# Zero products on TensorE in every head's slot of a softmax pass

**Profile.** The page is one execution under the profiler, slowest core; times in us unless marked ns, Lnnn a source line. Parts: engine busy times, 40 slices in busy tenths (PEclk is TensorE's granted clock), DMA queues, the critical chain, the costliest instruction groups (busy, mean ns, idle before and its releaser), DMA issues.

```text
span 194.8 us, 2976 instructions; the slowest of 8 cores (191.9 to 194.8 us)
## 1 busy us (share of the span) xinstructions
PE 171.7 (88%) x1065; PEld 117.7 (60%) x1065; DVE 114.4 (59%) x302; ACT 107.5 (55%) x203; POOL 48.6 (25%) x57
## 2 busy tenths in 40 slices
PE   7957999757459999998999999999899999998793
PEld 2413453244237454564999996688777675645692
DVE  0489986999992120048231415497857666372884
ACT  3129786687896666636645463447776565201530
POOL 4122681499923000001485302200000000021000
PEclk9995555555555556999999999999999999999999
DMA  6999700000001500036740000025200000000000
GB/s 172 265 220 308 263 8 0 2 2 3 2 0 22 221 3 0 0 131 261 150 97 0 0 0 3 3 63 126 54 3 0 0 3 0 0 3 2 0 0 27
DMA packets 4118, 11.78 MB, mean 60 GB/s; under 512 B 488, under 2 KB 1800, under 8 KB 3464
## 3 DMA queue, kind: packets, MB, share of 16 engines
q1 hardware_dynamic: 3816, 10.80, 19.8%
q10 hardware_dynamic: 288, 0.80, 1.4%
HBM read 9.09 MB, written 0.13 MB: 47 GB/s over the span
## 4 chain that ended last, share of the span: by engine, by line
PE 61%; DVE 18%; ACT 10%; issue 4%; DMA 2%; POOL 2%; DVEq 0%; POOLq 0%; ACTq 0%
PE ps L105 15%; PE ps L1101 7%; PE ps L1363 6%; PE ps L671 6%; ACT e1all L847 4%; PE ps L1340 4%; PE ps L583 4%; PE ps L633 4%; PE ps L547 3%; DMA first<-in_first 2%; DVE minv L985 2%; PE ps L1327 2%; DVE bst L1025 2%; PE ps L1328 1%; DVE e1all L1514 1%
## 5 line engine op out<-in xcount | busy, mean ns | idle before, releaser
L583 PE MATMUL ps<-K,Q 24*128 24x512 f32 x32 | 17.7, 672 | 7.9 <-ACT e1all L847 6.8
L847 ACT ACTIVATE e1all<-ps,minv 128x512 f32<-128x512 f32 x32 | 20.2, 692 | 6.3 <-DVE minv L985 6.1
L105 PE MATMUL ps<-XnTp,W1p 128*128 128x256 f32 x150 | 21.6, 288 | 0.3 <-ACT XnTp L1131 0.2
L1426 ACT ACTIVATE e1all<-e1all,mn 128x768 f32<-128x768 f32 x16 | 15.0, 937 | 11.5 <-DVE mn L1514 11.3
L1025 DVE BATCH_NORM_STATS2 bst<-e1all 128x6 f32<-128x512 f32 x32 | 20.5, 681 | 1.3 <-ACT e1all L847 1.1
L985 DVE TENSOR_REDUCE minv<-ps 128x2 f32<-128x1024 f32 x16 | 19.3, 1218 | 2.6 <-PE ps L583 2.6
L116 PE MATMUL ps<-zeros 128*128 128x512 bf16 x75 | 19.6, 410 | 1.2 <-DVE zeros L945 1.2
L105 PEld LDWEIGHTS ps<-XnTp,W1p 128*128 128x128 f32 x150 | 18.6, 189 | 1.4 <-ACT XnTp L1131 0.7
L1137 ACT ACTIVATE e1all<-ps,late 128x256 f32<-128x256 f32 x32 | 12.5, 472 | 9.9 <-PE ps L105 9.9
L583 PEld LDWEIGHTS ps<-K,Q 24*128 24x128 f32 x32 | 7.3, 291 | 16.2 <-ACT e1all L847 11.2
L437 POOL TENSOR_TENSOR W1p<-W1raw,W1p 128x512 fp32r<-128x512 f32 (+1 forms) x10 | 15.4, 1544 | 0.8
(11 more groups left out here) (221 smaller groups left out, 324.8 us busy)
## 6 DMA issues: line engine op xcount, KB each, us to landing
W1raw<-in_eW SPq DMA_DIRECT2D x2, 1024.0 KB, 16.1
W<-in_eW SPq DMA_DIRECT2D x2, 1024.0 KB, 13.3
W1raw<-in_up SPq DMA_DIRECT2D x1, 1152.0 KB, 5.2
e1all<-in_wod SPq DMA_DIRECT2D x1, 832.0 KB, 9.8
e2all<-in_wqkv SPq DMA_DIRECT2D x1, 768.0 KB, 10.4
Kc<-e2all SPq DMA_DIRECT2D x2, 384.0 KB, 4.5
keys<-in_keys ACTq DMA_DIRECT2D x1, 516.5 KB, 5.2
Kc<-Kc SPq DMA_DIRECT2D x1, 384.0 KB, 4.1
```

What stands on the lines that cost most here:

```text
L105: mm = nc.tensor.matmul(out, lhsT(i), rhs(j), start=(n == 0), stop=(n == len(PASSES) - 1))
L583: mm = nc.tensor.matmul(ps[:, 2 * (h % 2) + q, :], t["Q1"][base:base + ROWS, quad, q * P:(q + 1) * P], t["K1"][base:base + ROWS, quad, :], ...
L847: a = nc.scalar.activation(t["e1"][h % NE1ST][:, q, :], ps[:, 2 * (h % 2) + q, :], ACT.Exp, scale=-1.0, bias=t["minv"][h // GH][:, h % SID ...
```

**Timings so far.**

| what | value |
|---|---|
| time, median of 3 runs | 197.75 us (197.42 to 197.83) |
| profiled execution: its own time | 196.62 us |
| profiled execution: span of the slowest core (core 5) | 194.8 us |
| spans of the 8 cores | 191.9 to 194.8 us |
| mean granted TensorE clock, core 5 / the others | 0.842 / 0.857 to 0.867 |
| busy on core 5: TensorE, VectorE, ScalarE | 88%, 59%, 55% |

**Task.**

```python
scores = qk / math.sqrt(dk)
mean_sim = scores.mean(axis=(-2, -1))
max_sim = scores.max(axis=-1).mean(axis=-1)
probs = jax.nn.softmax(scores, axis=-1)
entropy_proxy = jnp.var(probs, axis=-1, ddof=1).mean(axis=-1)
feats = jnp.stack([mean_sim, max_sim, entropy_proxy], axis=-1)
hidden = jax.nn.gelu(_linear(feats, w1, b1), approximate=False)
hidden = jax.nn.gelu(_linear(hidden, w2, b2), approximate=False)
log_t = jnp.clip(_linear(hidden, w3, b3), LOG_T_MIN, LOG_T_MAX)
t = jnp.exp(log_t)[..., None]
attn_scores = qk / (2.0 * t)
attn = jax.nn.softmax(attn_scores, axis=-1)
...
out = jnp.einsum('bhqk,bhkd->bhqd', attn, V)
```

**Change tried.** In each of the 16 slots of the first pass's loop, as the last thing TensorE does in it, 2 to 7 zero products of 128 x 128 by 128 x 512 (bfloat16) are added, 67 in all. Their target is a PSUM bank free at that time (7, then 6, then 5, then 6 again). Three waits go with it, for copies out of those banks. Nothing else changes.

```diff
+WARM = (2, 4, 4, 2, 4, 2, 2, 4, 6, 6, 7, 5, 5, 5, 5, 4)
...
+    def warm(h):
+
+        if h == CT_STEP + 1:
+            pe.wait_ge(s["ct_out"], 1)
+        if h == V_STEP + 1:
+            pe.wait_ge(s["v_out"], 1)
+        if h == V_STEP + 3:
+            pe.wait_ge(s["k_whole"], QUADS - 1)
+        bank = 7 if h <= CT_STEP else 6 if h <= V_STEP or h > V_STEP + 2 else 5
+        keep_busy(nc, t, WARM[h], bank)
...
         if LAG <= h < H0 - 1:
             score2(h - LAG)
+        warm(h)
```

**Effect.** New time over old: 1.0326, so slower.

The changed kernel takes 202.95 us (median, 202.7 to 204.61) where the kernel before takes 197.58 us beside it: ratio 1.0326, 95% interval 1.0268 to 1.0384. It is slower by about 5.4 us. Ratios compare undisturbed executions alone, so they can differ from the quotient of two medians.

What follows compares the result with a forecast made beforehand. TensorE at 1.2 GHz and VectorE were taken to bound the kernel by turns. About 2.5 us in the first pass and 3 to 5 behind 60 us were put at about 6 us gained: 191.8 us, range 188.5 to 196.5.

Steps and rivals of the forecast that it cites:

- What bounds which stretch: From 16 to 77 us on the slowest core: TensorE at 1.2 GHz limits around 30 and from 60 us, VectorE around 50.
- VectorE's 2.58 us per head: Around 50 us, where VectorE was called the limit: one minimum of 1218 ns and two statistics of 681 ns per head.
- That the fill holds the clock, or wins it back within some 10 us since it leaves no gap: In the first pass: zero products keep TensorE at 2.4 GHz or regain it within some 10 us, leaving no gap at 1.2.
- The estimate that the fill fits in TensorE's idle time: In the first pass's slots: 67 zero products add 14 us at full clock, making TensorE busy 1.3 to 2.1 of 2.6 us.
- the way to the other side: Clock stays at 1.2 GHz through the pass; products take 29 us against some 17 idle; about 204 us; slower 0.14.
- The gain of 2.5 us in the first pass: First pass: VectorE bounds the slots, so only stretches limited by TensorE shrink, about 2.5 us in all.
- The gain behind 60 us: From 60 to 77 us: TensorE's work halves, ScalarE becomes the limit; 5 us on core 5, 3 to 4 on others.

**Why the prediction was wrong.**

The main cause: all eight cores lose TensorE's 2.4 GHz clock during slots 8 to 15, and at 1.2 GHz the zero products make TensorE the limit of each slot. The scores of heads 14 and 15 start 4.25 us apart on the slowest core in place of 2.42, and heads 8 to 15 (from the variances of heads 0 to 7 to those of heads 8 to 15) take 26.7 to 29.9 us in place of 21.6. With zero products in the first eight slots alone that stretch was back at 21.3 to 21.6 us on all cores; with them in the last eight alone it took 28.2 to 32.2 us, and the kernel 208.01 us. In a kernel with zero products in all slots and three long idle stretches of TensorE filled, cores of one execution took 22.65 us for that stretch when they kept 2.4 GHz and 29.2 us when they lost it, with the same zero products.

- **What bounds which stretch** was read rightly: TensorE at 1.2 GHz around 30 us and from 60 us, VectorE around 50 us. VectorE's 2.58 us per head is a sum of durations that overlap, though: before the change its minima of the last two heads start 2.42 us apart.
- **That the fill holds the clock, or wins it back within some 10 us since it leaves no gap**, is the step that failed. The fill does hold it at first: six of eight cores reached 38.5 to 42 us at 2.4 GHz, apart from up to 3.5 us on two of them, where it had been lost by 18 us. But the fills stand behind the scores, not in the waits. On core 0 a wait of 1.74 us was left and the clock fell 1.7 us behind it; with that wait filled, seven cores kept it to 46 or 47 us. Waits are not all of it: on core 0 the clock came back at 42.3 us and fell again at 45.7 with no wait above 0.35 us between. And it was not won back for good: on core 3 it stayed low from 38.4 to 65.7 us, and on core 0 TensorE was busy 5.00 us of 5 in two windows in a row at 1.2 GHz. "No gap" was taken for enough, and the runs show that it isn't. The Trainium skill, "TensorE: Matmul & The Clock Gate", section "HAM oscillation — how this bites in real kernels", says that long waits of TensorE for data inside a loop throttle it again each time. The trace agrees in part: the fall behind the 1.74 us went when that wait was filled, but near 16 us four cores waited 1.79 to 2.46 us and kept the clock. The same page, section "What's actually happening", has it that activity releases the throttle; these two windows of 5.00 busy us did not release it, and here the measurement decides.
- **The estimate that the fill fits in TensorE's idle time** holds at 2.4 GHz alone, and narrowly: with zero products in the first eight slots alone, a core at 2.4 GHz had VectorE busy 5.00 us of 5 at 20 us, but in heads 8 to 15 such a core, with three waits filled, still took 22.65 us in place of 21.6. At 1.2 GHz a slot holds 2.24 us of zero products beside 2.0 us of scores, and VectorE needs 2.42. That TensorE's work outgrows the slots was the way to the other side, 204 us, to which slower at all was given 0.14. Its number is close to the 202.95 us measured partly by luck: it had the clock low through the whole pass, and six cores kept it for most of the first eight slots.
- **The gain of 2.5 us in the first pass** was sized roughly well where the clock held, 2.5 to 3.6 us: the first eight heads took 23.0 to 23.9 us in place of 26.3 to 26.7 there. The two cores that lost the clock at 18.5 and 19.5 us and had it back at 32 and 30 took 28.2 and 27.3. For the whole pass the gain became a loss.
- **The gain behind 60 us** was put at 5 us for the slowest core and 3 to 4 for the others. From the second variances to the attention's output it took 22.3 to 22.8 us, against 26.4 on the core that regained the clock last before and 23.0 to 24.0 on the other seven: up to 4.1 us on that core, and 0.7 to 1.5 on the others. Those had little to win, and the clock dipped again between 66 and 76 us.
- **Eight cores were treated as one.** Each core keeps or loses the clock by itself, and the slowest sets the time. With zero products in the first eight slots alone, five cores spared up to 3.6 us there and three lost up to 3.7, and the kernel was slower (ratio 1.0134). With eight more of them in slot 0, all cores held the clock to 34.5 us or longer and it was faster (ratio 0.982, 193.41 us against 197.69).

What stays open: what makes the clock fall where no long idle stretch is left, at 43.5 to 45.4 us on five cores of the kernel with the three waits filled and at 45.7 us on core 0 of the changed kernel. No run separates the short pauses from the small products and the scores on 24 and 25 rows that fill that stretch.

**What to carry to other kernels.**

Price dummy work on TensorE at the lower clock: if a slot with its fill at 1.2 GHz is longer than the engine that bounds the slot, a lost clock costs more than a held one gives. Put the fill into the longest waits first, and look at every core for the clock, since one that loses it sets the time of all. Here, with zero products in the first eight heads' slots alone, eight more of 0.21 us in one wait turned a loss of 1.3% into a gain of 1.8%.

**What the runs showed that was not expected.**

- A fully busy TensorE did not get the clock back: from 50 to 60 us on core 0, scores of 24 and 25 rows and five zero products per slot, 10.00 us busy, at 0.50 throughout. It came back after seven zero products in a row on that core (42.3 us), after the nine at the pass's end (62.8 us), and after ten in a row in the kernel with three waits filled (51.7 us on core 5). That many in a row are not sure to do it: on core 3 the same seven, and on two cores of the other kernel the same ten, left it at 0.50.
- Cores of one execution with the same program part ways at the same wait: with zero products in the first eight slots alone core 0, idle 2.29 us ahead of the scores of head 2, kept the clock, and core 3, idle 2.04 us there, lost it. The length of one wait does not decide alone.
- The nine zero products at the end of the pass stood on the chain of the slowest core for 3.95 us, and yet leaving them out gained nothing that the runs can show: ratio 1.0298 in place of 1.0326. On four cores what followed then ran at 1.2 GHz to 80 us, in place of 63 to 70.
